# New queue places for the side work of a recurrence, two state buffers, and the expert bias as one product per block

### What does this kernel compute?

```python
# recurrence, over the normalized input xn
proj = einsum('btd,ed->bte', xn, W) + b
cand, g_z, g_r = split(proj, 3)
z, r = sigmoid(g_z), sigmoid(g_r)
def step(s, (c_t, z_t, r_t)):
    h_tilde = tanh(c_t + r_t * (u * s))
    return z_t * s + (1 - z_t) * h_tilde
...
x = x + layernorm(ys)
# experts: 8 experts, the best 2 for each token
scores = softmax(xt @ Wg + bg)
topk_probs, topk_idx = top_k(scores, 2)
h = gelu(einsum('nd,edh->enh', xt, W1) + b1)
eo = einsum('enh,ehd->end', h, W2) + b2
out = sum over k of topk_probs[n, k] * eo[topk_idx[n, k], n]
x = x + layernorm(out)
```

### What was edited?

All side work gets new ticks. A tile has 5 ticks instead of 4 (`SPU`), its GELUs stand 5 and 6 ticks after its up products instead of 2 and 3, its down products 10 instead of 6. The states (`link`) have two buffers by the block's parity. Squares, variances and the steps around them go in halves, each with its own semaphore count. The outer bias b2 is no longer a fifth product in every tile with a copy in the ring; instead the selected probabilities of a block are put into a matrix, transposed, and multiplied with a block-diagonal matrix of b2, and the result is added to the weighted rows. Indices and weights of a block (`slots`, `wsel`) get three buffers instead of two. Scatters and gathers stand two ticks apart. The normalized states share the buffer of the squares, and the transposed tokens that of `xT`.

```diff
-        RING, ROW = 4, 2 * H + P
+        RING, ROW = 4, 2 * H
...
-        link, z = sb("link", [P, ROWS, B, 3]), sb("z", [P, 2, ROWS, B])
+        link, z = sb("link", [P, 2, ROWS, B, 3]), sb("z", [P, 2, ROWS, B])
...
         def plan(last):
-            s = 1 if last else 2
-            at = {"turn": 0, "square0": 4, "var0": 7, "rs0": 7 + s, "scale0": 11 + s, "add": 11 + 2 * s,
-                  "square1": 11 + 3 * s, "var1": 14 + 3 * s, "rs1": 14 + 4 * s, "scale1": 18 + 4 * s}
...
+                at = {"turn": 0, "square0": 6, "var0": 8, "rs0": 10, "scale0": 14, "add": 15, "square1": 16, "var1": 18,
+                      "rs1": 20, "scale1": 24, "tokens": 25, "copy0": 30, "copy1": 31, "logits": 32, "max": 36, "shift": 37,
+                      "exps": 38}
+                at |= {name: 44 + n // 2 for n, name in enumerate(ROUTE)}
+                at |= {"count": 52}
+                at |= {name: 56 + n // 2 for n, name in enumerate(PLACE)}
+                at |= {"scatter": 60, "fetch": 112, "units": 126}
+            else:
+                at = {"turn": 0, "square0": 12, "var0": 14, "rs0": 16, "scale0": 22, "add": 24, "square1": 26, "var1": 28,
+                      "rs1": 30, "scale1": 36, "tokens": 38, "copy0": 47, "copy1": 48, "logits": 49, "max": 58, "shift": 59,
+                      "exps": 60}
+                at |= {name: 66 + n // 2 for n, name in enumerate(ROUTE)}
+                at |= {"count": 74}
+                at |= {name: 82 + n // 2 for n, name in enumerate(PLACE)}
+                at |= {"scatter": 87, "fetch": 127, "units": 138}
+            at |= {"turn_w": at["psum"] + 1}
+            at |= {"psel_copy": at["turn_w"] + (3 if last else 6)}
             return at
 
-        SPU = 4
+        SPU = 5
+        SCATTER = GATHER = 2
...
-            at |= {"whole": at["scatter"] + 20, "gather": end + 16, "weigh": end + 46, "r_square": end + 62,
-                   "r_var": end + 64, "r_rs": end + 69, "r_scale": end + 74, "finish": end + 79, "store": end + 80}
+            at |= {"gather": end + 22}
+            if i == 0:
+                at["gather"] = 2 * P + 38
+            if i == 1:
+                at["gather"] = 2 * P + 22
+            t = at["gather"] + 2 * B * GATHER + (20 if i == 0 else 8)
+            at |= {"weigh": t, "bias": t + 6, "add_bias": t + 10, "r_square": t + 17, "r_var": t + 19, "r_rs": t + 21,
+                   "r_scale": t + 27, "finish": t + 30, "store": t + 34}
...
                 for c in range(HCH):
                     if c % 2 == 0:
                         pe.wait_ge(hid_sb, 2 * M + c // 2 + 1)
-                    pe.matmul(out, hid[:, M % 3, c, :], ring[:, M % RING, H + P * c:H + P * c + P],
-                              start=(c == 0), stop=False)
-                pe.matmul(out, ones[0:1, :], ring[0:1, M % RING, 2 * H:ROW], start=False, stop=True)\
-                    .then_inc(down_ps, 1)
+                    mm = pe.matmul(out, hid[:, M % 3, c, :], ring[:, M % RING, H + P * c:H + P * c + P],
+                                   start=(c == 0), stop=(c == HCH - 1))
+                mm.then_inc(down_ps, 1)
...
+            def weigh_bias(j):
+                pe.wait_ge(diag_sb, 16 * B)
+                pe.wait_ge(pselT_sb, min(j + 3, NB))
+                pe.wait_ge(acc_sb, 2 * j)
+                for h in range(2):
+                    half = slice(4 * E * h, 4 * E * h + 4 * E)
+                    pe.matmul(ps[:, T_N + h, :], pselT[half, j % 3, :], b2_diag[half, :, :].rearrange("p t d -> p (t d)"),
+                              start=True, stop=True).then_inc(bias_ps, 1)
...
-                j, k = unit(s, 6)
+                j, k = unit(s, 10)
                 if k is not None:
                     down(j, k)
...
+            def copy_psel(i):
+                act.wait_ge(pselT_ps, i + 1)
+                act.wait_ge(bias_ps, 2 * max(0, i - 2))
+                act.copy(pselT[:, i % 3, :], ps[0:B * E, T_N + 1, 0:P]).then_inc(pselT_sb, 1)
...
             def carry(n):
-                state, q = link[:, P, :, S_], n % 2
+
+                q = n % 2
+                state = link[:, 1 - q, P, :, S_]
...
-                dve.wait_ge(y_ps, n)
+                dve.wait_ge(y_ps, 2 * max(0, n - 1))
...
+            def add_bias(j, c, of):
+                r, m, last = part(c, of, B)
+                dve.wait_ge(paired, 2 * j + c + 1)
+                dve.wait_ge(bias_ps, 2 * j + c + 1)
+                dve.tensor_tensor(accs[:, r, :], accs[:, r, :], ps[:, T_N + c, :].rearrange("p (t d) -> p t d", d=P), ALU.add)\
+                    .then_inc(acc_sb, 1)
```

More of the change, by code:

```diff
@@ L1178, in recurrence_and_experts @@
         weighed, acc_sb = sem("weighed"), sem("acc_sb")
-        N_LOADS, N_ZERO = 13, 12
+        pweighed, pselected, pselT_ps, pselT_sb, bias_ps, paired, diag_sb = (
+            sem("pweighed"), sem("pselected"), sem("pselT_ps"), sem("pselT_sb"), sem("bias_ps"), sem("paired"), sem("diag_sb"))
+        N_LOADS, N_ZERO = 13, 14
         ROUTE = ("den", "recip", "probs", "best0", "eq0", "rank0", "chosen0", "mask0", "rest", "best1", "eq1", "rank1",
                  "chosen1", "mask1", "sel", "cum")
-        PLACE = ("over", "tiles", "upto", "start", "place", "mslot", "slot_f", "slots", "passed", "owner_f", "owner")
+        PLACE = ("over", "tiles", "upto", "start", "place", "mslot", "slot_f", "slots", "passed", "owner_f", "owner", "pw",
+                 "psum")
@@ L1197, in plan @@
[L1197 to L1203, removed]
-            return at
-        SPU = 4
+                at = {"turn": 0, "square0": 6, "var0": 8, "rs0": 10, "scale0": 14, "add": 15, "square1": 16, "var1": 18,
+                      "rs1": 20, "scale1": 24, "tokens": 25, "copy0": 30, "copy1": 31, "logits": 32, "max": 36, "shift": 37,
+                      "exps": 38}
@@ L1210, in recurrence_and_experts @@
             end = at["units"] + SPU * (SLOTS - 1)
-            at |= {"whole": at["scatter"] + 20, "gather": end + 16, "weigh": end + 46, "r_square": end + 62,
-                   "r_var": end + 64, "r_rs": end + 69, "r_scale": end + 74, "finish": end + 79, "store": end + 80}
+            at |= {"gather": end + 22}
[6 more added lines that the diff above has]
+                   "r_scale": t + 27, "finish": t + 30, "store": t + 34}
+            if i == 1:
+                at |= {"r_rs": 2 * P + 105, "r_scale": 2 * P + 110, "finish": 2 * P + 113, "store": 2 * P + 118}
+            at["whole"] = at["gather"] + (2 * B * GATHER if i == NB - 2 else -6)
+            if i == NB - 1:
+                at["whole"] = at["units"] + 80
         TICKS = NB * P + WHEN[NB - 1]["store"] + 1
@@ L1268, in _ @@
             sp.dma_start(xg_d.rearrange("(n p) d -> p n d", p=P), xg[:, :, :]).then_inc(blanked, 16)
+            for t in range(B):
+                sp.dma_start(b2_diag[E * t:E * t + E, t % 4, :], b2_in).then_inc(diag_sb, 16)
             sp.wait_ge(packed1, 16)
-            sp.wait_ge(packed, 16 * (HCH + 2))
+            sp.wait_ge(packed, 16 * (HCH + 1))
             def fetch_slots(i):
@@ L1393, in _ @@
                     x_rsqrt(n, h)
-                if s // P + 1 < NB and s % P in (94, 106):
-                    whole_z(s // P + 1, s % P == 106)
+                if s // P + 1 < NB and s % P in (106, 117):
+                    whole_z(s // P + 1, s % P == 117)
                 for n in range(2 * B):
-                    for i in due(s, "scatter", n):
+                    for i in due(s, "scatter", SCATTER * n):
                         scatter(i, n)
-                    for j in due(s, "gather", n):
+                    for j in due(s, "gather", GATHER * n):
                         gather(j, n)
@@ L1476, in turn_states @@
                 pe.wait_ge(z_sb, GB * min(i + 2, NB))
+                pe.wait_ge(pselT_sb, i)
+                pe.wait_ge(acc_sb, 2 * max(0, i - 2))
                 for t in range(B):
                     mm = pe.matmul(ps[:, T_N + t // 4, P * (t % 4):P * (t % 4) + P],
[L1479 removed]
+                                   link[:, i % 2, 1:P + 1, t:t + 1, S_:S_ + 1].rearrange("p t b s -> p (t b s)"),
                                    centre_m[:, :], start=True, stop=True)
[L1481 removed]
+                    if t % 4 == 3:
+                        mm.then_inc(y_ps, 1)
             def turn_tokens(i):
[L1484 removed]
                 for t in range(B):
+                    if t % 4 == 0:
+                        pe.wait_ge(normed, 4 * i + 3 + t // 4)
                     mm = pe.transpose(ps[:, T_N + t // 4, P * (t % 4):P * (t % 4) + P], tok[:, t, :], ident[:, :])
@@ L1496, in logits, with turn_weights @@
                 mm.then_inc(lgt_ps, 1)
+            def turn_weights(i):
+                pe.wait_ge(pselected, i + 1)
+                pe.wait_ge(placed, i + 1)
+                pe.transpose(ps[0:B * E, T_N + 1, 0:P], psel[:, :, :].rearrange("p t e -> p (t e)"), ident[:, :])\
+                    .then_inc(pselT_ps, 1)
+            def weigh_bias(j):
```

(159 more changed lines are left out.)

72 lines of the change are left out of this document (34 added, 38 removed).

### What does the profiler show before the change?

One profiled execution on the slowest core, in us unless ns is written; L12 is line 12 of the kernel. 1 busy time (PEld: TensorE's weight loads), 2 busy tenths in 40 slices (PEclk: granted clock), 3 DMA queues, 4 the chain that ended last, 5 costly groups with the idle time before them and its releaser, 6 DMA issues. The chain is left out here.

```text
span 1782.6 us, 35067 instructions
## 1 busy us (share of the span) xinstructions
PE 1331.0 (75%) x11950; PEld 950.1 (53%) x11950; DVE 1094.2 (61%) x2659; ACT 966.2 (54%) x2327; POOL 729.3 (41%) x754
## 2 busy tenths in 40 slices
PE   5888848999999797999999799312238858477490
PEld 3666625666666554666666555100217747466480
DVE  3767646888888465888888555277667647631101
ACT  3666636787887234887878532245445636433130
POOL 4777665454554123554545221211151351633404
PEclk9989878999999899999999899655558969679695
DMA  2000010000000000000000000203024546546471
GB/s 57 2 2 2 2 59 3 2 2 2 2 1 2 28 1 14 2 2 2 2 2 2 1 1 1 72 27 104 1 97 158 163 143 207 189 146 214 154 224 38
DMA packets 70079, 94.90 MB, mean 53 GB/s; under 512 B 9830, under 2 KB 53392, under 8 KB 69904
## 3 DMA queue, kind: packets, MB, share of 16 engines
q1 hardware_dynamic: 65807, 84.27, 15.2%
q0 software_dynamic: 4096, 8.40, 1.4%
HBM read 76.74 MB, written 18.55 MB: 53 GB/s over the span
## 5 line engine op out<-in xcount | busy, mean ns | idle before, releaser
L610 POOL TENSOR_TENSOR lt_t_sin<-lt_raw,lt_rot 128x512 f32<-128x512 f32 x128 | 160.2, 1274 | 301.1 <-ACT lt_raw L822 289.0
L1630 ACT ACTIVATE re_add<-re_link 128x8 f32<-128x8 f32 x512 | 111.0, 217 | 194.8 <-DVE re_link L1805 189.5
L1805 DVE TENSOR_TENSOR_SCAN re_link<-re_mul,re_add 128x24 f32<-128x24 f32 x512 | 110.8, 216 | 85.2 <-ACT re_add L1630 44.6
L619 POOL TENSOR_TENSOR lt_t_cos<-lt_t_cos,lt_t_sin 128x1024 f32<-128x1024 f32 x64 | 151.6, 2369 | 9.2
L1456 PE MATMUL ps<-re_xgT,re_ring 128*128 128x128 f32 x736 | 115.9, 308 | 36.6 <-ACT re_xgT L1611 23.0
L850 ACT ACTIVATE lt_prob<-lt_prob 128x512 f32<-128x512 f32 x128 | 80.6, 629 | 100.5 <-DVE lt_prob L982 100.5
L670 PE MATMUL ps<-lt_wqkv,lt_hT 128*128 128x512 f32 x256 | 124.5, 610 | 6.1 <-ACT lt_hT L815 6.1
L1456 PEld LDWEIGHTS ps<-re_xgT,re_ring 128*128 128x128 f32 x736 | 101.2, 214 | 48.3 <-ACT re_xgT L1611 26.7
L1366 POOL DMA_INDIRECT re_xg_hbm<-re_tok,re_slots x64 | 63.3, 989 | 138.1 <-DVE re_slots L1974 119.8
L979 DVE TENSOR_REDUCE lt_mx<-ps 128x4 f32<-128x512 f32 x128 | 87.8, 686 | 40.5 <-PE ps L708 40.5
L1467 PE MATMUL ps<-re_ring,re_hid 128*128 128x128 f32 x736 | 107.2, 292 | 5.7 <-ACT re_hid L1617 5.7
(11 more groups left out here) (268 smaller groups left out, 3590.6 us busy)
## 6 DMA issues: line engine op xcount, KB each, us to landing
re_ring<-re_pack_hbm SPq DMA_DIRECT2D x92, 576.0 KB, 4.8
re_res_hbm<-re_res SPq DMA_DIRECT2D x20, 256.0 KB, 4.0
re_xg<-re_xg_hbm SPq DMA_DIRECT2D x4, 768.0 KB, 4.9
re_xg<-re_xg_hbm SPq DMA_DIRECT2D x4, 704.0 KB, 6.9
re_ring<-L_ffn_W_dram SPq DMA_DIRECT2D x2, 1024.0 KB, 6.8
re_pack_hbm<-L_ffn_W_dram SPq DMA_DIRECT2D x4, 512.0 KB
out_dram<-X SPq DMA_DIRECT2D x4, 512.0 KB, 5.1
re_pack_hbm<-re_late SPq DMA_DIRECT2D x1, 2032.0 KB
```

The lines of the kernel that those rows point to most:

```text
L610: pool.tensor_tensor(t[:, :, :, to], u[:, :, :, frm], r[:, :, to].unsqueeze(2).to_broadcast([P, 2, LH, half]), ALU.mult)\
L619: pool.tensor_tensor(t, t, t_sin[:, :], ALU.add).then_inc(roped, 1)
L1630: act.activation(add[:, i % 2, t + 1, :, H_], link[:, t, :, A_], ACT.Tanh).then_inc(h_sb, 1)
L1805: dve.tensor_tensor_scan(row[0], row[1], row[2], 0.0, ALU.mult, ALU.add).then_inc(linked, 1)
```

### What were the times without the change?

| what | us |
|---|---|
| median time of 3 runs | 1776.46 (1766.7 to 1786.16) |
| profiled execution, own time | 1784.44 |
| profiled execution, span in the trace | 1782.6 |
| first scan of the recurrence starts at | 1167.0 |
| last scan of the recurrence starts at | 1574.7 |
| scan L1805, busy in all (512) | 110.8 |
| tanh L1630, busy in all (512) | 111.0 |
| product L1807, busy in all (512) | 91.0 |

### Faster or slower?

New time over old: 0.9713, so faster.

The changed kernel takes 1726.26 us (median of 4 runs, 1725.04 to 1734.54); the kernel before took 1781.31 us in the runs beside it (median of 4, 1766.7 to 1787.3). The ratio of the mean times, 1728.0 and 1779.2 us, is 0.9713, with a 95% interval from 0.9641 to 0.9784: about 51 us less, faster by over 1%, and the median is within 2 us of the forecast.

What follows compares the result with a forecast made beforehand. The serial recurrence of 512 steps was taken to bound the last stage first, then the chain from routing the last block to its store. Terms -32 - 19 - 9 + 10 + 3 = -47 us gave 1728 us, between 1700 and 1758.

Steps and rivals of the forecast that it cites:

- Two waits at the weighing go, 22 us: In the recurrence, VectorE's waits of 12.41 and 9.72 us at the weighing of gathered rows should go.
- Two state buffers remove three waits, about 10 us: First step of each later block need not wait for state products, 3.38 us in one case; three times, about 10 us.
- The steps together were put at 32 us less: In the recurrence, VectorE's waits at the weighing and for state products should go, together 32 us.
- ScalarE's wait of 20.87 us behind the steps goes, and TensorE's of 19.44 us with it: In the tail, a square waiting for gathered rows moves behind about 13 tiles; counted as 19 us less.
- The routing's wait of 9.48 us for its count mostly goes, 9 us less: In the tail, the routing's wait for the count behind expert tiles mostly goes; counted as 9 us less.
- The later down products make tiles slower, some 10 us on the last 23: With a ring of four, weight fetches have one tile fewer to land; up to 3.4 us a tile, some 10 us lost.
- the forecast's 2.07 us for a set of products: In the expert tiles, a set of products at the slower clock takes 2.07 us, used to estimate the time per tile.
- The bias products vanish, 0.48 us a tile: In the expert tiles, the bias products, 0.48 us a tile, vanish; the sum has no separate term for them.
- The 3 us forecast for added copies and bias additions: Further ScalarE copies and bias additions were put at perhaps 3 us more.
- The slower outcome named as the strongest alternative: Later fetches stall GELUs between steps, 1.2 us on 69 tiles, and copies wait: about 1810 us; slower by over 1%: 0.05.

### Why was the prediction right, and where its terms were not?

The forecast was 1728 us, faster by over 1%; measured were 1726 us. The main cause of the gain is that the weighing of gathered rows (their product with the experts' probabilities) was moved behind the end of its gather, so that neither VectorE between the recurrence steps nor ScalarE between the GELUs stands in a wait for it: that part alone, made on the old kernel, took 1738.95 us against 1776.93 us, 38 us of a total of about 51. In the profiles it took 38.9 us out of the last stage, 24.1 in the steps and 14.8 behind them, and the whole change took 47.7 us out of it, 46.6 in the steps and 1.1 behind them.

- Two waits at the weighing go, 22 us: right. In the steps the wait fell from 22.1 us to none, and when in the changed kernel the weighing of block 0 was put back into its gather, a wait of 15.3 us returned, the steps grew by 21.4 us and the kernel took 1752.61 us. The Trainium skill, in "Perfetto Trace Analysis", section "Tensor Engine Instruction (MATMUL, LD_WEIGHTS)", says that ScalarE, VectorE and GpSimd execute strictly first in, first out. The traces agree: for 12.41 us VectorE ran no step, though the steps do not depend on the weighing.
- Two state buffers remove three waits, about 10 us: right for the waits, a little high for the time. The waits were 11.3 us. With the first step of each block made to wait as with one buffer, the changed kernel had 11.5 us of them and took 1732.52 us, 6 us more; in its profile the steps grew by 12.9 us and what follows them was 4.7 us shorter, so the stage lost 8.2 us.
- The steps together were put at 32 us less and became 46.6 us less. The step that failed is that only those two sorts of waits were counted. The other waits of VectorE in the same stretch fell too: 7.0 us for an rsqrt (the inverse root of a normalization) that stood behind 16 scatters in GpSimd's queue went, 3.1 us for the logits went, and the waits for the tanh fell from 44.6 to 37.7 us. Which of the moved pieces did each of these was not tried one by one.
- ScalarE's wait of 20.87 us behind the steps goes, and TensorE's of 19.44 us with it: right, it is 0.32 us now, and the old kernel with the weighing later has 6.39 us of it left.
- The routing's wait of 9.48 us for its count mostly goes, 9 us less: wrong, and this is the step that failed behind the steps. The wait is still 7.10 us, and the stretch from the last scan to the first up products of the last block grew from 77.3 to 87.2 us. The routing does not bound that stretch any more: its last scatter is issued 6.6 us sooner after the last scan, but the load of the scattered rows then comes 16.6 us behind it and not 2.2 us, because it stands in SP's queue behind weight fetches of block 2's tiles that wait for down products. Before, 4 of these 23 tiles had their up products ahead of the last scan, now none has. With the down products one tick earlier the load comes 70.3 us after the last scan in place of 75.7 us; no run moved the load alone.
- The later down products make tiles slower, some 10 us on the last 23: right in cause, near in size. A tile of the last block takes 3.18 us (73.1 / 23; the forecast said up to 3.4) against 2.82 us before without the stall ((84.3 - 19.4) / 23), 8.2 us in all. A lower clock is not the reason: TensorE's mean granted clock in these tiles was 0.95 of full speed, and 0.84 before, the stall included. Nor did the forecast's 2.07 us for a set of products hold, since all but two of the 23 sets of up products took 1.06 to 1.16 us; that the size came out near is in part luck. With the down products one tick earlier the kernel took 1713.69 us, and the stretch behind the steps 11.7 us less. The Trainium skill, in "DMA: Bandwidth & Descriptors", section "Rules for kernel authors", advises to issue a DMA early and to wait on its semaphore late, so that its fixed cost is overlapped. The traces agree: the landing did not get longer (3.8 us after, 4.8 before), the fetch was issued later, 0.2 us behind the down products that free its buffer.
- The bias products vanish, 0.48 us a tile: they do, but a tile that waits for its weights gains nothing from it. Tiles that wait for nothing follow each other by 1.78 us with the down products earlier, and by 2.39 us in the kernel before. The 3 us forecast for added copies and bias additions were not measured alone; from the last tile to the end it takes 46.5 us and took 46.3.

So the sum was right because two errors cancelled, which is luck. The steps brought 14.6 us more than forecast (46.6 against 32), and what follows them 13.9 us less (1.1 against 15: 19 and 9 gained, 10 and 3 lost). Measured behind the steps were 19.4 us gained with the stall, 8.2 us lost in the tiles, 9.9 us lost ahead of them and 0.2 us lost at the end. The slower outcome named as the strongest alternative, fetches that stall the GELUs between the steps, did not come: the waits of scans for their tanh fell.

### What carries over to other kernels?

Where engines work through their queues in order, look for every wait on the engine that sets the pace and ask which semaphore it sits on; moving the waiting piece back in the queue can be worth much without making anything faster, here 38 us for seven changed numbers. When products are spread further apart to give an engine time, count how many buffers of a ring are then in use at once: each tile more between the first and the last use of a buffer is a tile less for its next fetch. The queue that issues transfers is such a queue too: a load that stands behind a fetch waits for what the fetch waits for. A list of waits should be summed in full before a gain is forecast from the largest two.

### What did the runs show of the hardware that was not expected?

The stretch ahead of the last stage, with the same code in all kernels here but for the last stage's preparation, comes in two lengths. Two 200 us windows of that stretch (us, then per engine busy time and instructions, then TensorE's granted clock, DMA share, GB/s), in the kernel before and in the changed one:

```profile
400.00:600.00 200.00, 186.03 (x2095) 130.38 (x2094) 154.34 (x219) 149.13 (x304) 88.12 (x55) 0.97 0.02 6
600.00:800.00 200.00, 182.05 (x1402) 116.95 (x1402) 134.12 (x182) 112.49 (x213) 74.28 (x58) 0.97 0.03 6
```

```profile
400.00:600.00 200.00, 182.79 (x2070) 128.22 (x2081) 155.29 (x221) 149.27 (x304) 88.98 (x56) 1.00 0.03 7
600.00:800.00 200.00, 183.12 (x1481) 118.35 (x1493) 138.84 (x187) 117.63 (x224) 77.09 (x58) 1.00 0.02 4
```

In one sort of profile the mean granted clock of both windows is 1.00, the upper level of 2.4 GHz throughout, in the other 0.97, with some time at the lower level of 1.2 GHz, with TensorE about as busy in both (183 to 186 of 200 us in the first window). With 1.00 (the changed kernel, and it with one state buffer or with the earlier down products) the first scan starts at 1153.8 to 1155.6 us, with 0.97 (the kernel before, that with the later weighing, and the changed one with the weighing during the gather) at 1164.8 to 1171.5 us. Both sorts occur with the changed stage behind them, and what decides is open. It means that some 11 us of the difference between two profiles here, and perhaps between two runs, need not be the change, and that times of a stage are better compared from its own first instruction.
